# A transformer's norms of q and k moved from a power on GpSimd to logarithm, exp and a Newton step, in a new cyclic plan

### Which function is being tuned?

```python
def l2norm(t):
    return t / jnp.clip(jnp.linalg.norm(t, axis=-1, keepdims=True), 1e-12)
h = shift_token(x)
q, k, v = jnp.split(h @ wqkv, 3, axis=-1)          # 8 heads of 64
q = l2norm(q) * qs
k = l2norm(k) * ksc
q, k = rotary_xpos(q, k)
o = local_attention(q, k, v)                       # window of 64 and the one before it
x = x + o @ wo
h = shift_token(x)
h = layernorm(h) * lg + lb
a, g = jnp.split(h @ w1 + b1, 2, axis=-1)
x = x + (a * jax.nn.gelu(g, approximate=False)) @ w2 + b2
```

### Which lines change?

- The clamped sum of squares (`ssm`, now with three buffers) goes to ACT, which computes `y = exp(-0.5 * ln(ssm))`. POOL does one Newton step, `rn = y * (1.5 - 0.5 * ssm * y * y)`, in four operations on 128x16. The power on 128x16 is gone; the one on 128x1, of the layer norm, stays.
- All loads of activation tables are written by hand: one ahead of each stage, and in the transformer one ahead of the two Gelu and one behind them, every second step.
- Order and lags of all operations in the transformer are laid out anew on PE, ACT, DVE and POOL, with the waits that this needs. The loop has 48 steps instead of 50.

```diff
+EXP_LN_SET = "natural_log_exp_and_others"
+GELU_SET = "gelu_and_others"
...
-    ssm = sb("ssm", [128, 16], ctx=own)
+    ssm = sb("ssm", [128, 3, 16], ctx=own)
+    lns = sb("lns", [128, 16], ctx=own)
+    y = sb("y", [128, 3, 16], ctx=own)
+    yy = sb("yy", [128, 3, 16], ctx=own)
...
-    STEPS = NV + 18
+    STEPS = NV + 16
...
         def _(act):
+            nc.scalar.preload_act_table_set(EXP_LN_SET)
...
+                k, there = tile_of(n, 1)
+                if there:
+                    act.wait_ge(ssm_sb, k + 1)
+                    nc.scalar.activation(lns[:], ssm[:, k % 3, :], ACT.Ln).then_inc(lns_sb, 1)
+                    act.wait_ge(lns_sb, k + 1)
+                    nc.scalar.activation(y[:, k % 3, :], lns[:], ACT.Exp, scale=-0.5).then_inc(y_sb, 1)
+                if n % 2 == 1 and 0 <= n - 10 <= NV:
+                    nc.scalar.preload_act_table_set(GELU_SET)
+                    for lag in (11, 10):
                         k, there = tile_of(n, lag)
                         if there:
-                            if k >= 26:
+                            if k >= 27:
                                 wait(act, ag_sb, k + 1)
                             nc.scalar.activation(gl[:, k % 4, :], ag[:, k % 4, 1, :], ACT.Gelu).then_inc(gl_sb, 1)
+                    nc.scalar.preload_act_table_set(EXP_LN_SET)
...
         def _(pool):
...
-                    nc.gpsimd.tensor_scalar_max(ssm[:], ss[:, k % 3, :], 1e-24).then_inc(ssm_sb, 1)
-                    pool.wait_ge(ssm_sb, k + 1)
-                    nc.gpsimd.tensor_tensor(rn[:, k % 3, :], ssm[:], g["nhalf"][:].to_broadcast([128, 16]),
-                                            ALU.pow).then_inc(rn_sb, 1)
...
+                k, there = tile_of(n, 5)
+                if there:
+                    pool.wait_ge(y_sb, k + 1)
+                    nc.gpsimd.tensor_tensor(yy[:, 0, :], y[:, k % 3, :], y[:, k % 3, :], ALU.mult).then_inc(yy_sb, 1)
+                    pool.wait_ge(yy_sb, 3 * k + 1)
+                    nc.gpsimd.tensor_tensor(yy[:, 1, :], yy[:, 0, :], ssm[:, k % 3, :], ALU.mult).then_inc(yy_sb, 1)
+                    pool.wait_ge(yy_sb, 3 * k + 2)
+                    nc.gpsimd.tensor_scalar(yy[:, 2, :], yy[:, 1, :], -0.5, 1.5, ALU.mult, ALU.add).then_inc(yy_sb, 1)
+                    pool.wait_ge(yy_sb, 3 * k + 3)
+                    nc.gpsimd.tensor_tensor(rn[:, k % 3, :], y[:, k % 3, :], yy[:, 2, :], ALU.mult).then_inc(rn_sb, 1)
...
+                k, there = tile_of(n, 4)
+                if there:
+                    pool.wait_ge(ss_sb, k + 1)
+                    nc.gpsimd.tensor_scalar_max(ssm[:, k % 3, :], ss[:, k % 3, :], 1e-24).then_inc(ssm_sb, 1)
```

More of the change, by code:

```diff
@@ L15 @@
 X = mybir.AxisListType.X
+EXP_LN_SET = "natural_log_exp_and_others"
+GELU_SET = "gelu_and_others"
+GELU_TANH_SET = "gelu_apprx_tanh_and_others"
+SILU_SET = "silu_and_others"
 B, S, D = 16, 128, 128
@@ L892, in transformer @@
             "oT_sb o_ps p0_sb p1_sb pT0_ps pT0_sb pT1_ps pT1_sb pn0_sb pn1_sb qT_ps qT_sb qk_ps qk_sb rn_sb "
-            "rstd_sb s_ps sq_sb ss_sb st_sb t_sb v_ps v_sb w1_ps w2_ps wo_ps xhT_ps xhT_sb xh_sb ").split())
-    ssm_sb, ve_sb, rl0_sb, rl1_sb = (sem("d_" + n, own) for n in ("ssm_sb", "ve_sb", "rl0_sb", "rl1_sb"))
+            "rstd_sb s_ps sq_sb ss_sb ssm_sb st_sb t_sb v_ps v_sb w1_ps w2_ps wo_ps xhT_ps xhT_sb xh_sb y_sb ").split())
+    ve_sb, rl0_sb, rl1_sb, lns_sb, yy_sb = (sem("d_" + n, own) for n in ("ve_sb", "rl0_sb", "rl1_sb", "lns_sb", "yy_sb"))
     stored = sem("d_stored", own)
     cT_ready = g["cT_ready"]
-    STEPS = NV + 18
+    STEPS = NV + 16
     Q, K, VB, TA, TB, OB = 0, 1, 2, 5, 6, 7
@@ L925, in _ @@
             for n in range(STEPS):
-                k, there = tile_of(n, 4)
+                k, there = tile_of(n, 9)
                 if there:
-                    if k < 3 or k >= 29:
+                    pe.wait_ge(xh_sb, k + 1)
+                    turn(TA, lambda b: xh[:, k % 2, :], 1, xhT_ps)
+                k, there = tile_of(n, 7)
+                if there:
+                    if k >= 31:
+                        wait(pe, c1_sb, k + 1)
+                    nc.tensor.matmul(bank[:, VB, 0:DH], g["shift"][:], c1[:, k % 16, 2, :], start=True,
+                                     stop=True).then_inc(h_ps, 1)
@@ new lines, in _ @@
+                k, there = tile_of(n, 14)
+                if there:
+                    if k >= 25:
+                        wait(pe, c2_sb, k)
+                    if k >= 28:
+                        wait(pe, hh_sb, k + 1)
+                    for b, (_, w) in enumerate(HCH):
+                        ins = nc.tensor.matmul(bank[:, TB, 0:D], hh[0:w, k % 4, b * S:(b + 1) * S],
+                                               g["w2"][0:w, k // B, b * D:(b + 1) * D], start=(b == 0), stop=(b == 2))
+                    ins.then_inc(w2_ps, 1)
@@ new lines, in _ @@
+                k, there = tile_of(n, 0)
+                if there:
+                    wait(pe, ag_sb, k - 9)
+                    wait(pe, t_sb, k)
+                    for j in (0, 1):
+                        ins = nc.tensor.matmul(bank[:, (Q, K)[j], :], g["cT"][:, k, :],
+                                               g["wqkv"][:, k // B, j * INNER:(j + 1) * INNER], start=True, stop=True)
+                    ins.then_inc(qk_ps, 1)
+                k, there = tile_of(n, 3)
+                if there:
+                    wait(pe, c2_sb, k - 10)
+                    pe.wait_ge(qk_sb, k + 1)
+                    turn(TB, lambda b: qk[:, k % 2, INNER + b * 128:INNER + (b + 1) * 128], 4, kT_ps)
@@ new lines, in _ @@
+                k, there = tile_of(n, 6)
+                if there:
+                    pe.wait_ge(oT_sb, k + 1)
+                    for b in range(4):
+                        ins = nc.tensor.matmul(bank[:, OB, 0:D], oT[:, k % 2, b * 128:(b + 1) * 128],
+                                               g["wo"][:, k // B, b * D:(b + 1) * D], start=(b == 0), stop=(b == 3))
+                    ins.then_inc(wo_ps, 1)
+                k, there = tile_of(n, 3)
+                if there:
+                    wait(pe, xhT_sb, k - 5)
+                    turn(TA, lambda b: qk[:, k % 2, b * 128:(b + 1) * 128], 4, qT_ps)
@@ new lines, in _ @@
+                k, there = tile_of(n, 5)
+                if there:
+                    if k >= 30:
+                        wait(pe, pn1_sb, k + 1)
+                    wait(pe, kT_sb, k + 3, 32)
+                    turn(TB, lambda b: pa[:, k % 2, 1, b, :], 4, pT1_ps)
+                k, there = tile_of(n, 3)
+                if there:
+                    wait(pe, h_sb, k - 3)
+                    if k < 3:
+                        wait(pe, v_sb, k)
+                    nc.tensor.matmul(bank[:, VB, :], g["cT"][:, k, :], g["wqkv"][:, k // B, 2 * INNER:], start=True,
+                                     stop=True).then_inc(v_ps, 1)
@@ new lines, in _ @@
+                k, there = tile_of(n, 14)
+                if there and k < B:
+                    pe.wait_ge(c1_sb, k + 9)
+                    turn(OB, lambda b: g["ctok"][:, k + B, :], 1, cT_ps)
+                k, there = tile_of(n, 5)
+                if there:
+                    if k >= 30:
+                        wait(pe, xhT_sb, k - 3)
+                    wait(pe, qT_sb, k + 3, 32)
+                    turn(TA, lambda b: pa[:, k % 2, 0, b, :], 4, pT0_ps)
+                k, there = tile_of(n, 3)
@@ new lines, in _ @@
+                if there:
+                    wait(pe, p0_sb, k)
+                    if k < 2:
+                        wait(pe, qT_sb, k + 1)
+                    for par in range(2):
+                        nc.tensor.matmul(bank[:, SB[par], :], g["eye16"][:],
+                                         g["mask"][:].unsqueeze(1).to_broadcast([128, 4, 128]), start=True, stop=False)
+                    for b in range(4):
+                        for par in range(2):
+                            rows = slice(64 * par, 64 * par + 64)
+                            ins = nc.tensor.matmul(bank[:, SB[par], b * S:(b + 1) * S], qkT[rows, k % 2, b, :],
+                                                   qkT[rows, k % 2, 4 + b, :], start=False, stop=(b == 3))
+                    ins.then_inc(s_ps, 1)
@@ new lines, in _ @@
+                k, there = tile_of(n, 9)
+                if there:
+                    if k >= 28:
+                        wait(pe, ag_sb, k)
+                    if k >= 28:
+                        wait(pe, xhT_sb, k + 1)
+                    wait(pe, t_sb, k + 10, 32)
+                    for j in range(2):
+                        for c in range(3):
+                            ins = nc.tensor.matmul(bank[:, (Q, K)[j], c * S:(c + 1) * S],
+                                                   g["w1"][:, k // B, j, c * 128:(c + 1) * 128], xhT[:, k % 2, :], start=True,
+                                                   stop=True)
+                    ins.then_inc(w1_ps, 1)
@@ L937, in _ @@
```

(191 more changed lines are left out.)

39 lines of the change are left out of this document (5 added, 34 removed).

### What does the profiler show before the change?

The page is one execution under the profiler, slowest core; times in us unless marked ns, Lnnn a source line. Parts: engine busy times, 40 slices in busy tenths (PEclk is TensorE's granted clock), DMA queues, the critical chain, the costliest instruction groups (busy, mean ns, idle before and its releaser), DMA issues.

```text
span 728.4 us, 12682 instructions
## 1 busy us (share of the span) xinstructions
PE 625.0 (86%) x4680; PEld 503.7 (69%) x4680; DVE 446.0 (61%) x884; ACT 350.4 (48%) x1019; POOL 424.1 (58%) x362
## 2 busy tenths in 40 slices
PE   6520099999949999999589999999999999999886
PEld 4410067887849999999246767777777777767675
DVE  3973023333313433333479898898898899999853
ACT  0100023223322332332156787878878878767672
POOL 1767300000037500000499999999999999999955
PEclk9655589999979999999789999999999999999998
DMA  7711223333816755660000000000000000000000
GB/s 251 299 36 50 87 99 103 108 99 106 294 40 212 231 178 192 202 210 2 1 1 1 1 1 1 2 1 1 2 1 1 1 1 2 8 5 9 5 12 26
DMA packets 26122, 52.47 MB, mean 72 GB/s; under 512 B 3412, under 2 KB 17156, under 8 KB 25808
## 3 DMA queue, kind: packets, MB, share of 16 engines
q1 hardware_dynamic: 18640, 45.12, 18.7%
q0 software_dynamic: 2048, 3.96, 1.7%
q10 hardware_dynamic: 5376, 2.62, 1.2%
HBM read 43.54 MB, written 8.39 MB: 71 GB/s over the span
## 4 chain that ended last, share of the span: by engine, by line
PE 30%; ACT 11%; DVE 9%; issue 1%; DVEq 0%
PE bank L922 7%; ACT pa L1042 6%; PE bank L1003 4%; PE bank L954 4%; PE bank L1022 4%; PE bank L972 3%; DVE pa L1112 3%; PE bank L981 3%; ACT L1042 2%; PE bank L934 2%; PE bank L998 2%; ACT pT L1058 1%; PE bank L1033 1%; DVE ag L1136 1%; DVE ss L1150 1%
## 5 line engine op out<-in xcount | busy, mean ns | idle before, releaser
L1213 POOL TENSOR_TENSOR raw<-t 128x1024 f32<-128x1024 f32 x32 | 76.4, 2388 | 107.0 <-DVE t L1107 107.0
L714 POOL DMA_INDIRECT gy<-ybuf,gidx x32 | 31.9, 998 | 137.4 <-POOLq L531 127.9
L1219 POOL TENSOR_TENSOR rn<-ssm,nhalf 128x16 f32<-128x16 f32 x32 | 102.0, 3188 | 2.7
L1042 ACT ACTIVATE pa<-bank,nb 128x128 f32<-128x128 f32 x256 | 90.2, 383 | 1.1 <-DVE nb L1116 0.9
L571 PE MATMUL bank<-xsT,w 128*128 128x384 f32 (+1 forms) x256 | 79.1, 446 | 1.6 <-DMA w<-in_w 1.6
L659 DVE TENSOR_TENSOR h<-sg,bank 128x384 f32<-128x384 f32 (+1 forms) x64 | 31.2, 488 | 76.1 <-ACT sg L616 76.1
L954 PE MATMUL bank<-wqkv,cT 128*128 128x512 f32 x128 | 64.4, 627 | 8.6 <-DVE t L1107 7.7
L616 ACT ACTIVATE sg<-bank 128x384 f32<-128x384 f32 (+1 forms) x64 | 28.0, 438 | 83.7 <-PE bank L571 82.0
L1112 DVE TENSOR_TENSOR pa<-pa,rl 128x512 f32<-128x512 f32 x64 | 63.6, 994 | 2.2
L811 PE MATMUL bank<-x1Ts,wsel 128*128 128x128 f32 x512 | 64.5, 281 | 0.4 <-issue 0.4
L811 PEld LDWEIGHTS bank<-x1Ts,wsel 128*128 128x128 f32 x512 | 61.7, 197 | 0.7 <-issue 0.7
(11 more groups left out here) (153 smaller groups left out, 1443.6 us busy)
## 6 DMA issues: line engine op xcount, KB each, us to landing
wsel<-in_wskill SPq DMA_DIRECT2D x32, 768.0 KB, 4.5
w<-in_w SPq DMA_DIRECT2D x8, 512.0 KB, 3.6
xbuf<-zero SPq DMA_DIRECT2D x4, 640.0 KB, 10.3
xs<-xbuf SPq DMA_DIRECT2D x8, 320.0 KB, 4.0
w<-in_w SPq DMA_DIRECT2D x8, 256.0 KB, 3.1
wqkv<-in_wqkv SPq DMA_DIRECT2D x1, 1536.0 KB, 15.0
ybuf<-ys ACTq DMA_DIRECT2D x8, 192.0 KB, 3.6
xT<-in_xT SPq DMA_DIRECT2D x4, 256.0 KB, 3.7
```

What stands on the lines that cost most here:

```text
L1042: ins = nc.scalar.activation(pa[:, k % 2, par, b, :], bank[:, SB[par], b * S:(b + 1) * S], ACT.Exp, bias=nb[:, k % 2, h:h + 1], accum_out= ...
L1213: nc.gpsimd.tensor_tensor(raw[:, k % 2, :], t1[:, k % 2, :], t2[:, k % 2, :], ALU.add).then_inc(add_sb, 1)
L1219: nc.gpsimd.tensor_tensor(rn[:, k % 3, :], ssm[:], g["nhalf"][:].to_broadcast([128, 16]), ALU.pow).then_inc(rn_sb, 1)
```

### How long did it take before?

| what | value |
|---|---|
| time, median of 3 | 729.92 us (729.34 to 731.89) |
| the profiled execution's own time | 730.38 us |
| its span | 728.4 us |
| mean granted TensorE clock | 0.932 |
| PE busy | 625.0 us (86%) |
| DVE busy | 446.0 us (61%) |
| POOL busy | 424.1 us (58%) |
| ACT busy | 350.4 us (48%) |
| `L1219` POOL power | 32 x 3188 ns = 102.0 us |
| `L1213` POOL add | 32 x 2388 ns = 76.4 us |
| `L1230` POOL multiply | 32 x 1903 ns = 60.9 us |

### What happened to the run time?

Change in run time: +3.5%.

The change makes the kernel slower: 756.84 us median (754.70 to 758.06, 4 runs) against 730.90 us for before, a ratio of 1.0352 (95% interval 1.0317 to 1.0387). The profiled execution after has a span of 755.3 us, 26.9 us more than before.

The account below looks back on a forecast made before the run. The prediction took POOL and PE as both full in the steady part and POOL alone as leading late. Gains of 7, 3 and 4 us less 2 us gave net 12 us, hence 718 us, range 709 to 728.

Parts of the forecast that it names:

- The power leaves POOL: POOL, per tile: the 3128 ns power goes, four 128x16 operations cost at most 2.35 us, so POOL loses at least 0.78 us.
- A steady step wins 0.33 us: Transformer, some 22 steps from 400 to 640 us: each can win only about 0.33 us to PE's floor near 10.5; 7 us.
- I took POOL, busy 34.99 of 36 us, to be on the path: Transformer, 508 to 544 us: POOL and PE full at once, with part of POOL's saving of at least 0.78 us on the path.
- In the late steps POOL sets the pace: Transformer, from 652 us: POOL alone sets the pace; about 4 steps gain 0.7 us each, 3 us.
- The power is worth 4 us in the first steps: First steps of the transformer: the power is part of a serial chain, its removal worth perhaps 4 us.
- The deeper plan costs 2 us: Filling: stages of a tile lie further apart (14 steps instead of 10), leaving PE emptier; 2 us charged.
- The strongest way to slower: Longer filling and draining at half clock, POOL and ACT waiting for each other, no steady gain: 738 us; chance of slower 0.14.

### Why was the prediction wrong?

I predicted 718 us, faster; measured were 756.84 us, slower. The main cause is a collision that the new order brings about: POOL's add of 128x1024 (GpSimd) runs when DVE (VectorE) wants to divide the exponentials by their sums, one of the two divisions of a step takes 2.49 us instead of 0.69, and it stands in a loop that sets nearly every step of the middle. Moving this one add on POOL took 28.9 us off, to 727.91 us: the 22 steps in the middle then took 229.0 us, against 252.5 after and 241.6 before. The second cause is the length of the new plan: from the last tile's rotation to the end of its work (draining) it takes 71.1 us instead of 49.4.

- The power leaves POOL, and four small operations of at most 2.35 us in all come: right, and too careful. Newton costs 1.3 us, and POOL's busy time fell by 67 us. Between 430 and 600 us no wait of POOL for ACT (ScalarE) shows up after; in the whole run there are five for Newton's input, 7.1 us together.
- A steady step wins 0.33 us, down to PE's (TensorE's) own 10.5: this is the step that failed, and with the largest term, 7 us. The floor is right: with the add moved the step is 10.56 us and PE is busy 170 of 170 us. But I took for granted that relieving POOL lets PE reach it. After, the step is 11.48 us, where it was 10.98 in the mean of the middle. With the new arithmetic (and the table loads written by hand) in the old plan POOL's load in the middle fell by 23% and the mean step stayed (11.07 us, 733.43 us in all): the add met the division there too, 2.34 us in every second step.
- I took POOL, busy 34.99 of 36 us, to be on the path. The trace before already spoke against it: its chain of waits holds no piece of POOL from 352 us to the end, and POOL's add shows in it only by the divisions of DVE that it lengthens. In the long one of two alternating steps (11.16 us, the short one 10.52) it goes through a table load of ACT and the exponentials behind it:

```profile
524.76 1.28 ACT L1042
...
526.05 2.91 ACT pa L1042 x16
```

- In the late steps POOL sets the pace, and they gain 3 us: not borne out. In the window in which I read POOL as leading (652 to 664 us, 11.58 of 12 us) DVE was nearly as full (11.36), and around it, at 649, 660 and 672 us, the chain before goes through divisions that the add held, of 2.64, 1.92 and 2.65 us; the first:

```profile
649.27 2.64 DVE pa L1112
```

  Before, the late steps alternate between 10.5 to 10.9 and 12.1 to 12.3 us. With the new arithmetic in the old plan they still do, at 10.4 and 12.0; only with the add moved out of the way too are they 10.4 and 11.2. After, they take 11.47 like the others.
- The power is worth 4 us in the first steps: wrong. With the new arithmetic in the old plan the filling (the first rotation to that of tile 9) took 82.1 us, 81.0 before; with the power put back in the new plan it took 74.7, as after. What shortened it is the new plan.
- The deeper plan costs 2 us, in the filling: wrong in place and size. The filling got 6.4 us shorter although the clock stayed low longer (0.65 between 370 and 380 us, 1.00 before). The draining got 21.6 us longer. Filling and draining together are 145.7 us after and 130.5 before; with the add moved 141.4, with the new arithmetic in the old plan 129.5 to 129.9. All kernels with the new plan drain in 67.8 to 71.1 us and all with the old one in 47.5 to 49.4, so it is the plan's and not the arithmetic's; whether its lags or its order, and which stage's lag costs most, was not tried.
- The strongest way to slower that I named gave 738 us by the ends and by waits between POOL and ACT. Its first half was there, in the draining alone. Its second half wasn't, and the collision was not among my rivals, though the profile before had it: a division of 1.52 us under an add at 538.88 us, beside one of 0.69.

A gain near the one I had hoped for exists. With the new arithmetic in the old plan and the gate's products on POOL moved behind the add, so that the add is over when the division starts, the kernel takes 721.85 us, a ratio of 0.9861. How much of it is the arithmetic's, the table load's or the move's is open.

### What carries over to other kernels?

When work is taken off one engine, ask what its other operations will now coincide with: here a shift of 0.6 us between an add on GpSimd and a division on VectorE decides whether the division takes 0.8 or 2.5 us. An instruction that is longer than its twin of the same shape and line is the sign to look for, since here the stall counted as busy and the table of waits did not show it. A busy share near 100% is not yet a place on the path: here GpSimd had 34.99 of 36 us and no piece of the chain of waits. And compare pipelines by their whole length: the new plan left TensorE 61.56 us of matmuls after the last rotation, where the old one left 41.95, and its filling gave back 6.4 us only.

### What was not expected of the hardware?

- The stall goes by who starts first. In all seven kernels every division that starts under the add ends 0.54 to 0.56 us after it, wherever in the add it started (before: the add at 537.49 us ends at 539.85, the division at 540.40). A division that starts 0.19 us ahead of the add takes 0.77 us, and the add 2.81 instead of 2.36.
- Not every operation of GpSimd holds the division. In the two kernels that have the power of 128x16, all 32 divisions that start while it runs, from 0.15 us into its 2.9 to 3.45 us on, keep 0.69 us; the power itself takes 3.39 instead of 2.93 us where it starts 0.09 us behind a division. Which property of the operation decides it is not shown.
- DVE's rotation and its sum of squares, which run beside POOL's operations too, keep 1.2 us each: the first reads one of its inputs from PSUM, the second has one input.
- The power on GpSimd gets longer with the columns: 128x16 took 3128 ns and 128x1 took 577 ns, a multiplication of 128x16 220 ns.
